# A two-layer graph GRU on one core: a reordered opening and 14 early two-layer tiles instead of 12

### What does this kernel compute?

```python
def _ggc(x, adj, W, wih, whh, bih, bhh):
    m = adj @ (x @ W)
    gi = m @ wih.T + bih
    gh = x @ whh.T + bhh
    i_r, i_z, i_n = jnp.split(gi, 3, axis=-1)
    h_r, h_z, h_n = jnp.split(gh, 3, axis=-1)
    r = jax.nn.sigmoid(i_r + h_r)
    z = jax.nn.sigmoid(i_z + h_z)
    n = jnp.tanh(i_n + r * h_n)
    return (1.0 - z) * n + z * x
...
h = jnp.maximum(_layernorm(x, axis=-1), 0.0)
h1 = jax.nn.relu(_ggc(h, adj, W1, wih1, whh1, bih1, bhh1))
h2 = jax.nn.relu(_ggc(h1, adj, W2, wih2, whh2, bih2, bhh2))
return x + h2
```

### What was edited?

- x comes in four loads instead of six (blocks 3; 4 to 7; 8 to 15; 0 to 2), the first two ahead of the first tile; its pieces for the normalisation are cut a little differently. The constants (weights, identity, biases) shrink from 1036 to 652 columns by using both halves of the partitions, and are loaded behind the third tile instead of the first.
- VectorE sums and centres the next piece of x while ScalarE works on the one before; ScalarE loads its table for the square root with a dummy activation at the start.
- The weights are multiplied behind the ninth tile of turn 0 instead of the first. The transposes of turn 0 begin three tiles later and go through six PSUM areas in place of one.
- Early two-layer tiles: 6 of column 0 in turn 1, 5 of column 1 in turn 2 and 3 of column 2 in turn 3, where there were 5, 4 and 3; tiles (10, 0) and (11, 1) are new among them and are no longer done by block sums in turns 10 and 11. In turns 1 and 2 they stand at closer places. Each is now 8 products with 64 columns of state each, in two halves of PSUM, instead of 4 with 128 columns.

```diff
...
-    PIECES = [(3, 4), (4, 6), (6, 9), (9, 13), (13, 16), (0, 3)]
+    IDENT = slice(512, 640)
+    BIH, BHH = slice(640, 646), slice(646, 652)
+    COLS = 652
+
+
+    PIECES = [(3, 4), (4, 6), (6, 8), (8, 12), (12, 16), (0, 3)]
+
+    STRETCHES = [(3, 4), (4, 8), (8, 16), (0, 3)]
+    BEHIND_TILE = [None, None, 1, 4]
     ORDER = [b for piece in PIECES for b in range(*piece)]
 
 
...
+    H0_BEHIND = 3
+
+    W_KEPT_AT = 4
+
 
 
     number = {}
...
-    FORE_AT[1] = [(6, (15, 0)), (7, (14, 0)), (10, (13, 0)), (11, (12, 0)), (14, (11, 0))]
-    FORE_AT[2] = [(6, (15, 1)), (7, (14, 1)), (10, (13, 1)), (11, (12, 1))]
+    FORE_AT[1] = [(6,(15,0)),(7,(14,0)),(8,(13,0)),(9,(12,0)),(10,(11,0)),(11,(10,0))]
+    FORE_AT[2] = [(6,(15,1)),(7,(14,1)),(9,(13,1)),(11,(12,1)),(13,(11,1))]
     FORE_AT[3] = [(6, (15, 2)), (7, (14, 2)), (10, (13, 2))]
     EARLY = [tile for places in FORE_AT for place, tile in places]
     FORE_ROWS = sorted({tile[0] for tile in EARLY})
@@ -180,6 +187,7 @@
         mix_first = sb("mix_first", [P, HB])
         ln_stat = sb("ln_stat", [P, 3, NB * C])
         eps = sb("eps", [P, 1])
+        table_loaded = sb("table_loaded", [P, 1])
 
         up = [pb(f"up{k}", [P, BLK]) for k in range(2)]
 
@@ -192,6 +200,8 @@
         N_PART, S_PART = slice(0, HB), slice(HB, BLK)
         t_ps = hr[0][:, S_PART]
 
+        h0_ps = [bank[:, N_PART] for bank in (low[0], low[1], late[0], late[1], hr[0], up[1])]
+
         rz = [rz_first, sums[:, 0, 0]]
         n_gate = [n_first[:, :], sums[:, 0, 1, 0]]
         mix = [mix_first[:, :], sums[:, 0, 1, 1]]
...
@@ -280,16 +290,17 @@
                 sp.dma_start(ring[:, n % RING], adj[i, j]).then_inc(ring_in[n % RING], 16)
 
             def load_x(k):
-                b0, b1 = PIECES[k]
+                b0, b1 = STRETCHES[k]
                 sp.dma_start(x_tok[:, b0 * C:b1 * C, :], x[:, b0 * C:b1 * C, :]).then_inc(x_in[k], 16)
 
             load_x(0)
+            load_x(1)
             for t in range(NB):
                 for n, (kind, i, j) in enumerate(TURN[t]):
                     load_passing(2 if kind == "two" else 1, i, j)
-                    if t == 0 and n + 1 < len(PIECES):
-                        load_x(n + 1)
-                    if t == 0 and n == 0:
+                    if t == 0 and n in BEHIND_TILE:
+                        load_x(BEHIND_TILE.index(n))
+                    if t == 0 and n == 2:
                         sp.dma_start(cst[:, :], consts).then_inc(consts_in, 16)
                 for j in held(t):
                     s = hold_slot(t, j)
@@ -399,6 +410,8 @@
 
             def ahead_product(t, j, first):
                 tile = tile_of(1, t, j)
+                if t == 1 and first:
+                    pe.wait_ge(h0_kept, max(i for i in range(NB) if i % len(h0_ps) == len(h0_ps) - 1) + 1)
                 halves(up[t % 2], y[:, j], Y1, tile, first=first).then_inc(tile_done, 1)
 
             def both_product(t, j):
@@ -435,8 +448,9 @@
                 pe.wait_ge(late_added, g - 1)
                 tile = tile_of(1, i, j)
                 for c in range(C):
-                    last = pe.matmul(late[g % 2][:, :], y[:, j, c, :], tile[:, c, :], start=c == 0, stop=True,
-                                     skip_group_check=True)
+                    for half, state in ((LO, Y2), (HI, Y1)):
+                        last = pe.matmul(late[g % 2][half, :], y[:, j, c, state], tile[:, c, :], start=c == 0, stop=True,
+                                         skip_group_check=True)
                 last.then_inc(tile_done, 1)
 
             def late_products(row, cols):
@@ -470,10 +484,10 @@
             def turn_h0(i):
                 b = ORDER[i]
                 pe.wait_ge(h0_flat, 1 + [b0 <= b < b1 for b0, b1 in PIECES].index(True))
-                if i >= 1:
-                    pe.wait_ge(h0_kept, i)
+                if i >= len(h0_ps):
+                    pe.wait_ge(h0_kept, i - len(h0_ps) + 1)
                 for k in range(2):
-                    last = pe.transpose(t_ps[:, k * P:(k + 1) * P], hs[:, b, k * P:(k + 1) * P], cst[:, IDENT])
+                    last = pe.transpose(h0_ps[i % len(h0_ps)][:, k * P:(k + 1) * P], hs[:, b, k * P:(k + 1) * P], cst[:, IDENT])
                 last.then_inc(h0_turned, 1)
 
             def turn_h1(t):
@@ -485,7 +499,7 @@
             def combine_weights():
                 pe.wait_ge(consts_in, 16)
                 for layer in range(2):
-                    pe.matmul(iz[0][HI, WALL[layer]], cst[LO, WT[layer]], cst[LO, WIH[layer]], start=True, stop=True)\
+                    pe.matmul(iz[0][HI, WALL[layer]], cst[HI, WT[layer]], cst[HI, WALL[layer]], start=True, stop=True)\
                         .then_inc(w_multiplied, 1)
 
             def due_products(t):
@@ -513,10 +527,10 @@
                             pe.wait_ge(h0_ready, 1 + [b0 <= j < b1 for b0, b1 in PIECES].index(True))
                         ahead_product(t, j, n == 0)
                         if t == 0:
-                            if n == 0:
+                            if n == 8:
                                 combine_weights()
-                                pe.wait_ge(w_kept, 1)
-                            turn_h0(n)
+                            if n >= H0_BEHIND:
+                                turn_h0(n - H0_BEHIND)
                     elif kind == "two":
                         late_products(i, [j])
                     elif kind == "fore":
@@ -528,7 +542,10 @@
                         pe.wait_ge(h0_ready, len(PIECES))
                     ahead_product(t, j, n == 0 and not ahead(t))
                     if t == 0:
-                        turn_h0(len(ahead(0)) + n)
+                        turn_h0(len(ahead(0)) + n - H0_BEHIND)
+                if t == 0:
+                    for i in range(NB - H0_BEHIND, NB):
+                        turn_h0(i)
             for n, (kind, i, j) in enumerate(TURN[NB]):
                 step_of_chain(n, NB)
                 late_products(i, [j])
@@ -543,7 +560,7 @@
         def _(act):
             def keep_h0(i):
                 act.wait_ge(h0_turned, i + 1)
-                act.activation(hs[:, ORDER[i], :], t_ps, ACT.Copy).then_inc(h0_kept, 1)
+                act.activation(hs[:, ORDER[i], :], h0_ps[i % len(h0_ps)], ACT.Copy).then_inc(h0_kept, 1)
 
             def cat_state(q, row):
 
@@ -577,23 +594,21 @@
                 act.wait_ge(shared_ready, t)
                 act.activation(shared[HI, :], shared[LO, :], ACT.Copy).then_inc(shared_moved, 1)
 
+
             act.wait_ge(eps_set, 1)
-            kept = 0
-            for k, (b0, b1) in enumerate(PIECES + [PIECES[-1]]):
-                if k < len(PIECES):
-                    part, sq = slice(b0 * C, b1 * C), squares[k % 2]
-                    act.wait_ge(x_centred, k + 1)
-                    act.activation(sq[:, 0:(b1 - b0) * C, :], x_tok[:, part, :], ACT.Square).then_inc(x_squared, 1)
-                    act.wait_ge(squares_summed, k + 1)
-                    act.activation(ln_stat[:, 2, part], ln_stat[:, 2, part], ACT.Sqrt, bias=eps[:, :], scale=1.0 / D)\
-                        .then_inc(std_ready, 1)
-                if k == 1:
+            act.activation(table_loaded[:, :], eps[:, :], ACT.Sqrt)
+            for k, (b0, b1) in enumerate(PIECES):
+                part, sq = slice(b0 * C, b1 * C), squares[k % 2]
+                act.wait_ge(x_centred, k + 1)
+                act.activation(sq[:, 0:(b1 - b0) * C, :], x_tok[:, part, :], ACT.Square).then_inc(x_squared, 1)
+                act.wait_ge(squares_summed, k + 1)
+                act.activation(ln_stat[:, 2, part], ln_stat[:, 2, part], ACT.Sqrt, bias=eps[:, :], scale=1.0 / D)\
+                    .then_inc(std_ready, 1)
+            for i in range(NB):
+                if i == W_KEPT_AT:
                     act.wait_ge(w_multiplied, 2)
                     act.activation(cst[HI, 0:384], iz[0][HI, 0:384], ACT.Copy).then_inc(w_kept, 1)
-                if k >= 1:
-                    for _ in range(*PIECES[k - 1]):
-                        keep_h0(kept)
-                        kept += 1
+                keep_h0(i)
             act.wait_ge(h0_kept, NB)
             act.wait_ge(bias_ready, 1)
 
@@ -737,22 +752,38 @@
                 dve.tensor_tensor(mix[k], mix[k], rz[k][:, 1, :], ALU.mult).then_inc(z_applied, 1)
                 dve.wait_ge(z_applied, q + 1)
 
+            def rows_of(k):
+                return slice(PIECES[k][0] * C, PIECES[k][1] * C)
+
+            def spread(column, k):
+                return column.unsqueeze(2).to_broadcast([P, (PIECES[k][1] - PIECES[k][0]) * C, D])
+
+            def total(k):
+                dve.wait_ge(x_in[[b0 <= PIECES[k][0] and PIECES[k][1] <= b1 for b0, b1 in STRETCHES].index(True)], 16)
+                return count(dve.tensor_reduce(ln_stat[:, 0, rows_of(k)], x_tok[:, rows_of(k), :], AX.X, ALU.add))
+
+            def centre(k, summed):
+                part = x_tok[:, rows_of(k), :]
```

(38 more changed lines are left out.)

### Where does the old version spend its time?

The page is one execution under the profiler, slowest core; times in us unless marked ns, Lnnn a source line. Parts: engine busy times, 40 slices in busy tenths (PEclk is TensorE's granted clock), DMA queues, the critical chain, the costliest instruction groups (busy, mean ns, idle before and its releaser), DMA issues.

```text
span 934.8 us, 14387 instructions
## 1 busy us (share of the span) xinstructions
PE 911.9 (98%) x5876; PEld 418.5 (45%) x5876; DVE 610.4 (65%) x938; ACT 110.8 (12%) x239; POOL 239.8 (26%) x313
## 2 busy tenths in 40 slices
PE   6899999999999999999999999999999999999996
PEld 1223334344443535454453645546455464553332
DVE  5411414265374848585776958879687798886887
ACT  3220100000101010100001010010100101002553
POOL 1200202033141413141432414324143252441100
PEclk9999999999999999999999999999999999999999
DMA  9999999999999999999999999999999999999993
GB/s 361 421 422 421 421 421 421 421 420 422 420 421 421 416 420 399 422 383 423 388 410 418 364 422 388 407 409 363 422 386 408 407 385 389 354 404 422 382 371 124
DMA packets 53634, 371.62 MB, mean 398 GB/s; under 512 B 5952, under 2 KB 8128, under 8 KB 8896
## 3 DMA queue, kind: packets, MB, share of 16 engines
q1 hardware_dynamic: 53568, 370.70, 97.6%
HBM read 368.58 MB, written 2.10 MB: 397 GB/s over the span
## 4 chain that ended last, share of the span: by engine, by line
PE 91%; DMA 7%; DVE 1%; ACT 1%; issue 0%; DVEq 0%; ACTq 0%
PE low L415 35%; PE late L387 25%; PE up L387 21%; DMA ring<-adj_tiles 6%; PE late L438 5%; PE hr_ps L464 1%; PE hr_ps L461 1%; PE iz_ps L461 1%; PE up L461 1%; PE hr_ps L482 1%; PE up L464 0%; DMA hs<-x_tok 0%; PE hr_ps L476 0%; PE iz_ps L488 0%; ACT L588 0%
## 5 line engine op out<-in xcount | busy, mean ns | idle before, releaser
L387 PE MATMUL up<-ring,y 128*64 128x512 f32 x728 | 171.4, 607 | 12.6 <-DVE y L754 8.1
L387 PE MATMUL late<-ring,y 128*64 128x512 f32 x728 | 168.1, 596 | 0.8 <-DVE acc L660 0.8
L660 DVE TENSOR_TENSOR acc<-late,acc 128x512 f32<-128x512 f32 x135 | 92.7, 687 | 104.7 <-PE late L387 54.1
L415 PE MATMUL low<-ring,terms 128*64 128x256 f32 x864 | 157.5, 379 | 0.0
L346 POOL TENSOR_TENSOR terms<-y 128x256 f32<-128x256 f32 x108 | 92.5, 856 | 190.6 <-PE low L415 189.5
L671 DVE TENSOR_TENSOR sums<-ring 128x512 f32<-128x512 f32 x108 | 113.6, 1052 | 36.3 <-PE low L415 22.2
L415 PE MATMUL low<-ring,y 128*64 128x256 f32 x864 | 111.6, 379 | 0.0
L415 PE MATMUL low<-sums,y 128*64 128x256 f32 x864 | 111.6, 379 | 0.0
L415 PEld LDWEIGHTS low<-ring,terms 128*64 128x64 f32 x864 | 90.2, 137 | 46.7
L415 PE MATMUL low<-sums,terms 128*64 128x256 f32 x432 | 110.9, 379 | 0.0
L387 PEld LDWEIGHTS up<-ring,y 128*64 128x64 f32 x728 | 49.8, 138 | 107.6 <-issue 88.9
(11 more groups left out here) (114 smaller groups left out, 647.5 us busy)
## 6 DMA issues: line engine op xcount, KB each, us to landing
ring<-adj_tiles SPq DMA_DIRECT2D x302, 1024.0 KB, 12.0
hold<-adj_tiles SPq DMA_DIRECT2D x45, 1024.0 KB, 12.8
hold<-x_feat SPq DMA_DIRECT2D x2, 1024.0 KB, 11.9
out_feat<-hold SPq DMA_DIRECT2D x16, 128.0 KB, 5.4
hs<-x_tok SPq DMA_DIRECT2D x3, 384.0 KB, 14.1
cst<-consts SPq DMA_DIRECT2D x1, 518.0 KB, 6.8
hs<-x_tok SPq DMA_DIRECT2D x1, 512.0 KB, 11.7
hs<-x_tok SPq DMA_DIRECT2D x1, 256.0 KB, 5.7
```

The lines of the kernel that those rows point to most:

```text
L387: last = pe.matmul(acc[half, :], st[:, c, cols], tile[:, c, :], start=first and c < 2, stop=True, skip_group_check=True)
L415: return pe.matmul(low[bank][half, part], st, moving, start=first, stop=True, skip_group_check=True)
L660: dve.tensor_tensor(acc2[:, row, :], late[g % 2][:, :], acc2[:, row, :], ALU.add).then_inc(late_added, 1)
```

### How long did it take before?

| | |
|---|---|
| median of 3 runs | 937.54 us (937.22 to 938.15) |
| the profiled execution, its time | 936.61 us |
| its span in the profile | 934.8 us |
| TensorE matmul busy | 911.9 us (98%) |
| TensorE weight load busy | 418.5 us (45%) |
| VectorE busy | 610.4 us (65%) |
| GpSimd busy | 239.8 us (26%) |
| ScalarE busy | 110.8 us (12%) |
| moved by DMA | 371.62 MB, mean 398 GB/s |
| adjacency tiles loaded to the ring / to `hold` | 302 / 45 |

### Faster or slower?

The kernel needs nearly the same time, 0.2% less.

The changed kernel takes 935.62 us (median of 22 runs, 934.71 to 937.89) against 937.44 us for the kernel before beside it (22 runs, 936.66 to 938.67): ratio 0.998, 95% interval 0.9975 to 0.9986. It is 1.8 us faster. The profiled execution after took 935.6 us, its span is 933.8 us. That pair of profiles shows 1.0 us, since the profiled execution before (936.61 us) lay 0.8 us under its own median. Gains are therefore taken from medians, and small differences between two traces are to be read with care: one and the same tile comes up to 0.8 us apart in traces of the same opening.

The account below looks back on a forecast made before the run. After its opening the kernel was taken as TensorE-bound, with the tile stream binding before. Dearer early tiles +1.1, swallowed waits -1.0, constants -0.5 and x -0.4 summed to -0.8 us: 936.8 us, range 934.9 to 938.3.

Parts of the forecast that it names:

- The early tile's 16 narrow matmuls take what its 8 wide ones take.: Early two-layer tiles on TensorE: narrow matmuls, two at a time, were expected to take the wide ones' time, 3.56 us per tile.
- The early tiles about cancel: +1.1 us for dearer tiles, -1.0 us for swallowed waits of turn 2.: Two more early tiles cost TensorE +1.1 us; the one in turn 1 lets the stream run ahead, swallowing turn 2's waits, -1.0.
- Behind the waits of turn 2 the end is TensorE's work alone, and the second tile is done where TensorE is bound.: The end is the stream's last hold on TensorE plus TensorE work behind it; the second added tile falls in that work.
- The constants give 0.47 us of stream and the longer rows of x 0.4.: Opening: constants lose 384 columns, 0.20 MB, 0.47 us of stream; longer x rows return a third of 1.3 us, 0.4 us.
- The x term: First 20 us: longer rows of x give back an estimated third of the 1.3 us lost at the start, 0.4 us.
- An earlier start of TensorE is worth nothing by itself.: Opening: starting TensorE earlier gains nothing, since the stream holds it again after 25 us.
- Slower if the narrow products pair badly.: Turn 2's waits stay and 14 early tiles' narrow matmuls lose 0.1 us each, giving 939.5 us; slower had chance 0.12.

### Why was the prediction right in its direction and too small?

The forecast was 936.8 us, a gain of 0.8, in a range of 934.9 to 938.3; the time fell into the range, with a gain of 1.8 us. That the number came so close is in part luck: the forecast took 0.9 us from the new opening and let the early tiles lose 0.1, while the early tiles gave most of the gain. The main cause of the 1.8 us is that two of the three parts work only together: the new list of early tiles, and the narrow form (a product with 64 columns of state for each half of PSUM, in place of the wide form's one with 128). List and narrow form, without the new opening, gave 1.36 us (936.40 against 937.76 us); the list alone gave none (937.90 against 937.76) and the narrow form alone 0.19 (937.32 against 937.51), within the noise. The stream of tiles holds the kernel until about 264 us: there VectorE waits for a tile of the ring, and behind its sums waits the addition that TensorE needs. The list sends two more tiles through the stream before that moment (2.49 us each at 421 GB/s, 4.98 us) and takes two block-sum tiles out of turns 10 and 11, where TensorE alone binds (2 x 3.02 = 6.04 us; both turns took 55.07 us in place of 58.09). The net is -1.06 us, if TensorE keeps up with the stream, and the narrow form sees to that. In the traces the new list brings TensorE to the gates of turn 6 later by 5.29 us under the old opening and 4.85 under the new in the narrow form, less than the 6.05 us that it wins from there to turn 13, but by 6.8 us in the wide form, which is more. The new opening adds about -0.5 us.

One rival is open: the list also sets the early tiles at other places. In turn 2 they stand in four groups between one-layer products, where there were two. At 0.35 us a group (below) that is an estimated 0.7 us of what the wide form loses under the new list. No run added the two tiles without the new places, so how much of the interplay belongs to the places is not shown.

Point by point:

- *The early tile's 16 narrow matmuls take what its 8 wide ones take.* This is the step that failed. Each group of wide tiles between one-layer products costs about 0.35 us more (5.50 against 5.15 us for one early tile and one one-layer tile), a price of going from 64 columns to 128 and back; in turns 2 and 3 the new list has six such groups, 2.1 us. The step took a duration from a row that holds two tiles, 7.13 / 2, and left out the slower products around them. Timed from start to start, three one-layer tiles take 5.15 us (103.68 to 108.83 in the trace after), so two take 3.43, and that is what the narrow form takes. The Trainium skill, "TensorEngine Tiling (Array Packing)", Tiling Modes, says that changing the tiling mode drains the engine. The traces agree that the change costs time, 0.35 us for there and back.
- *The early tiles about cancel: +1.1 us for dearer tiles, -1.0 us for swallowed waits of turn 2.* Both terms were wrong. An early tile took 3.43 us, which makes the first term 2 x (3.43 - 3.02) = 0.8 us. The waits stayed, 0.90 us against 1.02. The forecast let the sixth early tile of turn 1 cost TensorE 3.56 us, so that the stream (2.49 us) would run ahead. But from the second-layer tile in front of the early tiles to the first-layer tiles of `hold` at the end of turn 1, TensorE took 33.25 us before and 35.64 after, 2.39 more, so the stream gained no lead. Even with the wide form under the new list and opening it took 35.99, only 2.74 more, and 0.67 us of waits stood; that the six tiles now form one group, where five formed three, would account for most of it, but was not run apart. And the sum should have run along the stream, not along TensorE: +4.98 - 6.04.
- *Behind the waits of turn 2 the end is TensorE's work alone, and the second tile is done where TensorE is bound.* So it was in the kernel before, where TensorE shows no wait from turn 2 until 846 us; in the changed kernel it is not. TensorE was busy without a gap from 160 to 220 us, but DMA ran there at 421 GB/s as well, and VectorE's wait for the ring of 2.56 us in turn 5 stood in the trace before (the row below this point). With 0.9 us less work TensorE met the stream again: under the new opening and the old list, the narrow form brought it to the gates of turn 4 0.94 us earlier than the wide form, and it waited 1.07 us in turn 5. Both bounds lay within about a microsecond of each other.

```profile
258.95 0.95 DVE L671 TENSOR_TENSOR sums<-ring 128x512 f32<-128x512 f32 x1 [2.56 <-DMA ring<-adj_tiles]
```

- *The constants give 0.47 us of stream and the longer rows of x 0.4.* Each of the four combinations of list and form was measured with the old opening and with the new; the new one gained 0.33 to 0.74 us, 0.5 on average, and in the traces the sixth tile of turn 2 starts 0.08 to 0.91 us earlier, 0.47 on average. That fits the constants alone. The x term is not seen: the first 20 us moved 350 GB/s, 351 before. The two were not run apart.
- *An earlier start of TensorE is worth nothing by itself.* The runs agree: with the new opening the first product starts at 8.61 to 9.05 us, behind a tile that comes later, and with the old at 8.11 to 8.13, once 8.99; yet the kernels with the new opening are the faster ones.
- *Slower if the narrow products pair badly.* They pair as the one-layer tiles do; the sign was the other way.

### What carries over to other kernels?

An engine that is 100% busy shows that it binds, not that nothing else does: where the DMA queues are full in the same stretch, look for the next engine's wait for data (here VectorE's) before the engine's savings are counted. When two limits lie close, a change that relieves one can be worth nothing until the other moves too, as the narrow form alone was here (937.32 against 937.51 us), so such parts are to be tried in pairs and not only one by one. Time a piece of work from the start of its neighbour before to the start of its neighbour behind, since the price of a switch hides in the neighbours.

### What did the runs show of the hardware?

- Products with 128 columns of state among products with 64 cost about 0.35 us a group, nearly whatever its length: 0.30 us over six tiles together, 0.35 us for one.
- Two products with 64 columns of state each, over the same 512 columns of a tile, and one product with 128 take nearly the same time when they run in a row: 20.60 us for six tiles in the narrow form, 20.80 in the wide.
- Two executions with the same opening delivered the same tile 0.8 us apart (118.64 and 119.44 us for the sixth tile of turn 2, old opening and old list, wide and narrow form), nearly half of the gain that was to be explained. By one trace with each opening (118.64 and 118.52 us, old list and wide form) the new opening would have been put at 0.1 us.
